# One total order of single steps instead of rows of a schedule, with folded scale and bias, and one subtraction of layer 2 on GpSimd

## The edit

The rows are replaced by one list of single steps, ORDER, that covers the whole run. Each engine walks it and takes its own kinds. Accumulator banks (five for all but the transposes and the taps, instead of four for layers 1 to 3) and ring slots are given out in the list's order to whatever comes next. Semaphores count the kind of a step instead of its place in a row. Around the turn from image 0 to image 1 the list reads:

The core of the diff:

```diff
-AHEAD = SLOTS // HT - 1
-RES = 3
+RES = 2
+BANKS = 5
...
-                    if it[0] == "take":
-                        wait_past(pool, ticked, 2 * UNITS * ib)
-                        pool.wait_ge(a_step, A_STEPS * (ib + 1))
-                        for u in range(AHEAD):
-                            gather(u, ib)
-                    if it[0] == "blend" and it[1] + AHEAD < UNITS and it[2] == 0:
-                        gather(it[1] + AHEAD, ib)
...
-                        pool.tensor_tensor(tick[:, p:p + 1], tick[:, 0:1], tick[:, 0:1], ALU.add).then_inc(ticked, 1)
...
+                if it[0] == "gather":
+                    _, i, u, q = it
+                    h, k = u // TAPS, u % TAPS
+                    if (u, q) == (0, 0):
+                        pool.wait_ge(tabled[i], table_dmas(i))
+                        pool.wait_ge(a_step, A_STEPS * nth(("positions", i)))
+                    for t in (2 * q, 2 * q + 1):
+                        n = HT * (UNITS * i + u) + t
+                        if t % 2 == 0 and n >= SLOTS:
+                            b = (n - SLOTS) // HT
+                            pool.wait_ge(blended, 6 * nth(("blend", b // UNITS, b % UNITS, q)))
...
+                elif it[0] == "exlow":
+                    _, i, h, m = it
+                    cols = slice(h * HALF, (h + 1) * HALF)
+                    pool.wait_ge(ex_high, nth(("exhigh", i, h, m)))
+                    pool.tensor_tensor(xs[1][:, m, cols], slot(("exval", i, h, m)), xs[0][:, m, cols].bitcast(fp32),
+                                      ALU.subtract).then_inc(ex_low, 1)
```

The scale of layer 0's last product is multiplied into its weights once (two sets of transposes), and its bias is added together with x by VectorE; the bias of layer 1 becomes one more row of the correlation's weights. With the scale and the bias gone, the high and the low part of layers 0 and 1 are made without a finished value in between:

```diff
-                        act.activation(res[:, (KC * h + m) % RES, :], res[:, (KC * h + m) % RES, :], ACT.Relu,
-                                       bias=col(L0_B3 + m)).then_inc(res_relu, 1)
-                        act.wait_ge(res_relu, n)
-                        act.activation(x1[0][:, m, PADK + HR * h:PADK + HR * (h + 1), :],
-                                       res[:, (KC * h + m) % RES, :].rearrange("p (a b) -> p a b", b=W),
-                                       ACT.Copy).then_inc(x1_high, 1)
+                    act.activation(x1[0][:, m, PADK + HR * h:PADK + HR * (h + 1), :],
+                                   grid_rows(res[:, (2 * KC * i + KC * h + m) % RES, :]),
+                                   ACT.Relu).then_inc(x1_high, 1)
...
+                elif kind == "mixhigh":
+                    act.wait_ge(mix_done, nth(("mixB", i, h, m)))
+                    act.activation(xs[0][:, m, h * HALF:(h + 1) * HALF], at_bank(("mixA", i, h, m))[:],
+                                   ACT.Relu).then_inc(mix_high, 1)
...
+                elif kind == "mixlow":
+                    dve.wait_ge(mix_high, nth(("mixhigh", i, h, m)))
+                    dve.scalar_tensor_tensor(xs[1][:, m, cols], at_bank(("mixA", i, h, m))[:], 0.0,
+                                             xs[0][:, m, cols].bitcast(fp32), ALU.max,
+                                             ALU.subtract).then_inc(mix_low, 1)
```

More of the change, by code:

```diff
@@ L44 @@
[L44 to L95, removed]
@@ L98, in row_items @@
[L98 to L128, removed]
@@ L131, in build_schedule @@
[L131 to L152, removed]
@@ L155, in build_prologue @@
[L155 to L177, removed]
@@ L180 @@
[L180 to L200, removed]
@@ L203, in wait_past @@
-def wait_past(eng, sem, value):
-    if not (isinstance(value, int) and value <= 0):
-        eng.wait_ge(sem, value)
+ORDER = """
+conv1.0.0 res.0.0.1 conv1.0.1 mid.0.0 taps.0.0 mid.0.1 taps.0.1 tapped.0.0 taps.0.2 tapped.0.1 midT.0.0 tapped.0.2
+pixels.0.0 shift.0 table.0.0 midT.0.1 positions.0 conv1.1.0 pixels.0.1 table.0.1 mid.1.0 taps.1.0 gather.0.0.0
+midT.1.0 xload.2.0 conv1.1.1 gather.0.0.1 mid.1.1 gather.0.1.0 pixels.1.0 weigh.0.0.0 midT.1.1 w3turn taps.1.2
+taps.1.1 w3scale xload.2.1 gather.0.1.1 weigh.0.0.1 conv1.2.0 blend.0.0.1 weigh.0.1.0 gather.0.2.0 tapped.1.1
@@ new lines, in ordinals, with nth, over @@
+def ordinals():
+    seen, nth = {}, {}
+    for it in ORDER:
+        seen[it[0]] = seen.get(it[0], 0) + 1
+        nth[it] = seen[it[0]]
+    return nth
+NTH = ordinals()
+def nth(*items):
+    return max(NTH[it] for it in items)
+def over(kind, *key):
+    return [(kind, *key, m) for m in range(KC)]
+BANK_OF = {"conv1": "mid", "midT": "pixels", "taps": "tapped", "shift": "positions", "turnw": "splitlow",
+           "w3turn": "w3scale", "w3back": "w3s",
+           "gram": "copies", "mixA": "mixlow", "corrT": "gslow", "red": "redval", "cvA": "cvval", "out0": "xsum"}
@@ new lines, in gives_back, with assign @@
+def gives_back(it):
+    if it[0] == "ex":
+        return ("exval", it[1], *it[3:]) if it[2] == 2 else ("final", it[1], *it[3:])
+    return (BANK_OF[it[0]], *it[1:])
+def assign(count, users):
+    place, before, free, uses = {}, {}, list(range(count)), [0] * count
+    ends = {}
+    for it in ORDER:
+        if it in users:
+            b = free.pop(0)
+            place[it], before[it] = b, uses[b]
+            uses[b] += 1
+            ends[users[it]] = b
+        if it in ends:
+            free.append(ends[it])
+    return place, before
@@ new lines, with slot_stores @@
+BANK, BANK_USES = assign(BANKS, {it: gives_back(it) for it in ORDER if it[0] in BANK_OF or it[0] == "ex"})
+BANK_USER = {(BANK[it], BANK_USES[it]): it for it in BANK}
+RING_OF = {"redval": "redlow", "cvval": "cvlow", "exval": "exlow", "final": "store"}
+SLOT, SLOT_USES = assign(RING, {it: (RING_OF[it[0]], *it[1:]) for it in ORDER if it[0] in RING_OF})
+SLOT_USER = {(SLOT[it], SLOT_USES[it]): it for it in SLOT}
+def slot_stores(slot, uses):
+    return sum(SLOT_USER[slot, n][0] == "final" for n in range(uses))
@@ L275, in conv_seq_kernel @@
             offb_t = sb("offb_t", [P, OFFS], stack=early)
+            w3_s = sb("w3_s", [P, C], stack=early)
             mid = sb("mid", [P, HW], stack=early)
@@ new lines, in conv_seq_kernel, with at_bank, table_dmas @@
+        BORDERS = 7 + 2
+        RETURNED = {"mid": mid_done, "pixels": pixels_done, "tapped": tapped_done, "positions": a_read,
+                    "splitlow": low_done, "copies": copies_done, "mixlow": mix_low, "gslow": gsT_low,
+                    "w3scale": w3_scaled, "w3s": w3_done, "redval": red_value, "cvval": cv_value, "exval": ex_value, "xsum": res_summed}
+        def at_bank(it):
+            return bank[BANK[it]]
+        def table_dmas(image):
+            return 16 * (5 if image < 2 else 4)
@@ new lines, in group_loads, with finals, corr_before, corr_after @@
+        def group_loads(group):
+            return 16 * len([s for s in SPLITS if s[3] == group])
+        def finals(it):
+            return len([f for f in ORDER if f[0] == "final" and f[2] == it[2] and NTH[f] <= NTH[it]])
+        def corr_before(it):
+            return sum(corr_steps(e) for e in ORDER[:ORDER.index(it)])
+        def corr_after(it):
+            return corr_before(it) + corr_steps(it)
+        def corr_steps(it):
+            return CORR_STEPS[it[0]][it[3] if it[0] == "win" else 0] if it[0] in CORR_STEPS else 0
@@ new lines, in slot, with wait_slot @@
+        def slot(it):
+            return ring[:, SLOT[it], :]
+        def wait_slot(eng, it):
+            if SLOT_USES[it]:
+                last = SLOT_USER[SLOT[it], SLOT_USES[it] - 1]
+                if last[0] == "final":
+                    eng.wait_ge(stored[SLOT[it]], 16 * slot_stores(SLOT[it], SLOT_USES[it]))
+                else:
+                    low = {"redval": red_low, "cvval": cv_low, "exval": ex_low}[last[0]]
+                    eng.wait_ge(low, nth((RING_OF[last[0]], *last[1:])))
@@ L392, in _, with rows_of, grid_rows @@
+        def rows_of(h):
+            return slice(1 + HR * h, 1 + HR * (h + 1))
+        def grid_rows(v):
+            return v.rearrange("p (a b) -> p a b", b=W)
         @block.sync
@@ L471, in _ @@
+            for n in range(RING):
+                sp.wait_ge(stored[n], 16 * slot_stores(n, len([k for k in SLOT_USER if k[0] == n])))
         @block.gpsimd
@@ L546, in product, with take, conv_taps @@
                 return pe.matmul(ps, w[1], a[0], start=False, stop=stop)
+            def take(it):
+                if BANK_USES[it]:
+                    last = gives_back(BANK_USER[BANK[it], BANK_USES[it] - 1])
+                    if last[0] == "final":
+                        pe.wait_ge(final_done[last[2]], finals(last))
+                    else:
+                        pe.wait_ge(RETURNED[last[0]], nth(last))
+                return at_bank(it)
+            def conv_taps(layer, h, ps, taps):
+                for k in taps:
+                    row, col = HR * h + k // 3, k % 3
+                    last = product(ps[:], [wc[layer][p][:, k, :] for p in range(2)],
+                                   [hp[p][:, row:row + HR, col:col + W] for p in range(2)], k == 0, k == TAPS - 1)
+                return last
             pe.wait_ge(ld_first, 32)
             pe.wait_ge(ident_done, 1)
```

(181 more changed lines are left out.)

969 lines of the change are left out of this document (509 added, 460 removed).

## The program it belongs to

```python
# layer 0: bottleneck with a deformable 3x3 convolution (128 channels inside)
out = relu(bn1(conv1x1(x)))
offset = conv3x3(out)                      # 18 offsets for each pixel
out = deform_conv3x3(out, offset)          # 9 taps, each bilinear from 4 gathered pixels
x1 = relu(bn3(conv1x1(relu(bn2(out)))) + x)
# layer 1: 5x5 local self correlation, l2-normed, joined with x1, then a 1x1 convolution
gs = l2norm([sum_c x1[y+dy, x+dx] * x1[y, x] for dy, dx in 5x5])
x2 = relu(W @ concat(x1, gs) + b)
# layers 2 and 3: 1x1 reduce, 3x3 conv, 1x1 expand, added to the input, relu
x3 = relu(bn(w3 @ relu(bn(conv3x3(relu(bn(w1 @ x2)))))) + x2)
out = relu(bn(w3 @ relu(bn(conv3x3(relu(bn(w1 @ x3)))))) + x3)
```

## The kernel as it stood

| | before |
|---|---|
| median of 3 runs | 678.29 us (675.65 to 683.2) |
| the profiled execution, its own time | 677.83 us |
| its span | 676.0 us |
| mean granted TensorE clock | 0.95 of full speed |
| TensorE matmul busy | 587.0 us (87%) |
| VectorE busy | 438.7 us (65%) |
| ScalarE busy | 372.6 us (55%) |
| GpSimd busy | 357.7 us (53%) |

### Its profile

One profiled execution on the slowest core, in us unless ns is written; L12 is line 12 of the kernel. 1 busy time (PEld: TensorE's weight loads), 2 busy tenths in 40 slices (PEclk: granted clock), 3 DMA queues, 4 the chain that ended last, 5 costly groups with the idle time before them and its releaser, 6 DMA issues.

```text
span 676.0 us, 8371 instructions
## 1 busy us (share of the span) xinstructions
PE 587.0 (87%) x2560; PEld 425.2 (63%) x2560; DVE 438.7 (65%) x1287; ACT 372.6 (55%) x762; POOL 357.7 (53%) x453
## 2 busy tenths in 40 slices
PE   6948884568979979999799799999798899999988
PEld 2645562228747656788476476886565677977766
DVE  3257699764987788349887774588867855452322
ACT  3235364653755486556555775565656955444632
POOL 2288888845588888304888886037888800000000
PEclk9969988578989999999989999999899899999989
DMA  8689996626256776552567667514567623000003
GB/s 304 216 236 348 373 350 205 185 83 199 79 144 192 199 216 191 168 184 63 137 184 198 193 194 215 188 33 120 166 196 203 196 69 129 28 1 0 1 0 125
DMA packets 46951, 110.05 MB, mean 163 GB/s; under 512 B 6575, under 2 KB 14831, under 8 KB 46778
## 3 DMA queue, kind: packets, MB, share of 16 engines
q0 software_dynamic: 23040, 75.52, 37.8%
q1 hardware_dynamic: 23866, 34.00, 14.5%
HBM read 96.94 MB, written 12.55 MB: 162 GB/s over the span
## 4 chain that ended last, share of the span: by engine, by line
PE 41%; POOL 32%; DVE 8%; issue 8%; DMA 6%; ACT 5%; SPq 0%; ACTq 0%; DVEq 0%; POOLq 0%
POOL patch L512 26%; PE bank L544 11%; PE bank L546 10%; PE bank L545 10%; POOL tick L510 6%; PE bank L663 3%; DVE samp L1041 3%; PE bank L699 2%; PE bank L709 2%; DMA patch<-patch_table,idx_all 2%; DMA patch<-patch_tables,idx_all 2%; ACT ring L804 2%; PE bank L561 1%; DMA res<-in_x 1%; PE bank L689 1%
## 5 line engine op out<-in xcount | busy, mean ns | idle before, releaser
L1041 DVE SCALAR_TENSOR_TENSOR samp<-patch,wgt_all,samp 128x128 f32<-128x128 f32 x864 | 237.8, 345 | 54.6 <-ACT samp L839 53.5
L512 POOL DMA_INDIRECT patch<-patch_tables,idx_all x216 | 217.3, 1006 | 49.1 <-issue 34.4
L839 ACT ACTIVATE samp<-patch,wgt_all 128x128 f32<-128x128 f32 x288 | 102.1, 395 | 90.1 <-DMA patch<-patch_tables,idx_all 53.6
L510 POOL TENSOR_TENSOR tick<-tick 1x1 f32<-1x1 f32 x144 | 58.4, 406 | 107.9 <-DVE samp L1041 81.5
L699 PE MATMUL bank<-sampT,w 128*128 128x512 f32 x144 | 81.1, 649 | 4.8 <-ACT sampT L845 4.8
L512 POOL DMA_INDIRECT patch<-patch_table,idx_all x72 | 76.2, 1058 | 16.8 <-issue 12.2
L689 PE MATMUL bank<-ident_r,samp 128*128 128x128 f32 x288 | 48.5, 295 | 35.6 <-DVE samp L1041 35.6
L689 PEld LDWEIGHTS bank<-ident_r,samp 128*128 128x128 f32 x288 | 36.7, 151 | 59.4 <-DVE samp L1041 52.4
L804 ACT ACTIVATE ring<-bank,prm 128x512 f32<-128x512 f32 x64 | 44.2, 701 | 45.0 <-PE bank L546 23.1
L1063 DVE TENSOR_TENSOR xs_low<-ring,xs_high 128x512 fp32r<-128x512 f32 x64 | 43.2, 688 | 30.1 <-ACT xs_high L808 30.1
L544 PE MATMUL bank<-x_high,l1w_high 128*128 128x512 f32 x128 | 56.7, 443 | 0.7 <-ACT ring L804 0.7
(11 more groups left out here) (166 smaller groups left out, 1191.0 us busy)
## 6 DMA issues: line engine op xcount, KB each, us to landing
res<-in_x SPq DMA_DIRECT2D x32, 256.0 KB, 3.9
out_y<-ring SPq DMA_DIRECT2D x32, 256.0 KB, 2.1
xa<-in_x SPq DMA_DIRECT2D x7, 1024.0 KB, 10.5
patch<-patch_tables,idx_all POOLq DMA_INDIRECT x216, 3.7
patch_tables<-midT SPq DMA_DIRECT2D x11, 256.0 KB, 8.9
patch<-patch_table,idx_all POOLq DMA_INDIRECT x72, 5.6
xa<-in_x SPq DMA_DIRECT2D x4, 256.0 KB, 5.2
xa<-in_l1wt SPq DMA_DIRECT2D x1, 1024.0 KB, 15.1
```

Of the source, the lines that this page charges most:

```text
L510: pool.tensor_tensor(tick[:, p:p + 1], tick[:, 0:1], tick[:, 0:1], ALU.add).then_inc(ticked, 1)
L512: pool.indirect_dma_start(patch[:, n % SLOTS].rearrange("p a c -> p (a c)"), None, table, bass.IndirectOffsetOnAxis(ap=idx_all[:, ib, e:e ...
L839: act.activation(samp[:, u % 2, t, :], patch[:, n % SLOTS, 0, :], ACT.Copy, scale=wgt_all[:, ib, (HT * h + t) * TAPS + k, 0:1]).then_inc(w ...
L1041: dve.scalar_tensor_tensor(o_, g_, w_, o_, ALU.mult, ALU.add).then_inc(blended, 1)
```

## Measured

The kernel now needs 2.5% less time.

The changed kernel takes 664.31 us in the median of 10 runs (658.73 to 669.46), the kernel before 681.13 us in 10 runs beside it; the ratio is 0.9754, with a 95% interval of 0.971 to 0.9799. So it is 2.5% faster, 21 us above the predicted 643 us and inside the predicted range.

What follows compares the result with a forecast made beforehand. The prediction took TensorE to bound the kernel and summed 676 - 27 - 9 - 3 = 637 us, then gave back 6 us for 643 us, with 80% between 618 and 674 us.

Steps and rivals of the forecast that it cites:

- 27 us of early idle time: First 200 us, 54.7 us of TensorE idle time: gathers running from one image into the next remove about half, 27 us.
- 9 us of later: Remaining 476 us, holding 34.3 us of TensorE idle time: about a quarter, 9 us, goes.
- 3 us by a better clock: Stretch of 120 to 200 us, granted a clock of 0.82: denser work takes another 3 us off busy time.
- 6 us given back for GpSimd's part and other waits: 6 us added back for GpSimd's subtractions holding layer 3 up, the slower last image and waits in a fixed order.
- TensorE bounds the kernel: Whole kernel: matmuls busy 587.0 of 676.0 us, so all other work can cost at most 89.0 us.
- Layer 3's wait for GpSimd's result: Layer 3: held up by a subtraction behind a blocked gather or a gather behind a subtraction; within the 6 us.
- The strongest way to the other side: Order fits other durations; three steady images give back some 12 us each, about 688 us; slower by over 1%: 0.13.

## Looking back

### Why the prediction was wrong

**The cause of the measured outcome.** The kernel is 2.5% faster because two parts of the change gain about as much each and a third takes one of the two away. With the new order alone (its banks and buffers included, subtractions on VectorE, ScalarE's extra passes put back) the kernel takes 0.9785 of the time before. The folding of scale and bias, which shortens ScalarE's part of the chains in layers 0 and 1, brings it to 0.9532, 650 us. Layer 2's subtractions on GpSimd bring it back to 0.9754, 664 us. The last two were measured in either setting, and they add up: with the passes put back, GpSimd's part costs 0.019 instead of 0.022, and beside GpSimd's part the folding brings 0.023 instead of 0.025.

**In the prediction's terms.** It forecast 676 - 27 - 9 - 3 + 6 = 643 us: gains of 39 us from the new order (27 us of early idle time, 9 us of later, 3 us by a better clock), 6 us given back for GpSimd's part and other waits, and nothing for the folding. Measured, the new order alone gained about 15 us (0.0215 of 681 us), GpSimd's part cost 14 us and the folding gained 16 us. So the step that failed most is the size of the order's gain, and next the price of GpSimd's part; that the time still came out within 21 us of 643 us is luck, since a gain that the sum did not hold made good for GpSimd's part. The sum also starts at the span of one execution, 676.0 us, 5 us below the median of 681.13 us.

**Right: TensorE bounds the kernel, and the gain lies in its idle time.** It fell from 89.0 to 74.3 us. Two thirds of that, 10.0 us, came in the first 200 us, where the prediction had most of it.

**Wrong: 6 us given back for GpSimd's part and other waits.** The prediction set the 58.4 us of ticks (the tiny additions that go) against 22 to 44 us of subtractions that come, and took GpSimd to have less to do. Its busy time rose from 357.7 to 381.5 us. Moving the subtractions alone to VectorE saved 14 us (650.13 against 664.31 us; 0.0222 of 681 us is 15 us). The size of the subtraction was right, 40.7 us in all. What failed is the account of engine time. A median tick took 0.18 us and all but hid in the 0.3 us between two gathers, so taking it away gave GpSimd next to nothing. In the kernel before two gathers with a tick between them look like this, and two in the changed kernel like the lines behind it:

```profile
49.38 0.95 POOL L512 DMA_INDIRECT patch<-patch_table,idx_all  x1 [0.30 <-issue]
50.34 0.18 POOL L510 TENSOR_TENSOR tick<-tick 1x1 f32<-1x1 f32 x1
50.67 0.96 POOL L512 DMA_INDIRECT patch<-patch_table,idx_all  x1 [0.15 <-issue]
```

```profile
48.80 0.95 POOL L568 DMA_INDIRECT patch<-patch_table,idx_all  x1 [0.30 <-issue]
50.06 0.95 POOL L568 DMA_INDIRECT patch<-patch_table,idx_all  x1 [0.30 <-issue]
```

And the subtractions cost VectorE's time as well: single blends took up to 6.3 us beside them, and never more than 0.42 us without. The 21 us that VectorE was spared came back on its blends, 259.4 us busy instead of 237.2.

Gathers standing in line are at most a part of it: with VectorE subtracting and GpSimd merely waiting in the same places, the kernel took 652.62 us, 0.959 with an interval of 0.9517 to 0.9663. Layer 3's wait for GpSimd's result, which the prediction had named, is there: TensorE waited 6.3 us for it, and 0.6 us for the same values where VectorE made them. By the traces that is 5.7 of the 9.6 us by which TensorE's idle time differs (74.3 against 64.7 us). But a loss does not need it: GpSimd subtracting constants that nobody reads was enough to lose all of the gain, 681.34 us. How much of the 14 us goes through the blends, how much through later gathers and how much through layer 3's wait is open, since that last run slowed the blends less and took more of GpSimd's time.

**Wrong, and the largest error: half of the early idle time, 27 us, goes.** 10.0 us went, and with VectorE doing the subtractions no more than that (54.7 to 46.6 us), so GpSimd's part is not why. From 120 to 200 us it fell by 9.9 us: the first blend of image 1 began at 151.1 us instead of 170.5 us, close behind the last ones of image 0. But from 60 to 120 us it rose by 2.8 us. Until image 0 has been gathered the list gives TensorE little to do, and the last of its 72 gathers was issued at 143.5 us instead of 133.6 us. The bulk of layer 1 did not start sooner: 72 of image 0's 96 correlation matmuls ran from 168.5 us on, where all 96 of the kernel before ran from 154.6 us on. Why image 0's gathers came later was not tested.

**Wrong by half: a quarter of the later idle time, 9 us, goes.** It went from 34.3 to 29.6 us, 4.7 us. The last image's first correlation began at 568.4 us instead of 573.7 us, so all that lies ahead of it, the early part and the steady images, won 5.3 us by the traces, and the last image, which runs alone, 6.1 us.

**Open: another 3 us off the matmuls by a better clock, from 120 to 200 us.** There the granted clock went from 0.82 to 0.84, but from 60 to 120 us it went from 0.94 to 0.82, and in the two traces the matmuls took 3.3 us more in all. These traces are no fair pair for it: the profiled execution of the changed kernel had the lowest mean clock of its twelve, 0.941 with a median of 0.953, and fifteen executions of the kernel before had a median of 0.945. So over all executions the clock rose a little. For the same reason the trace without GpSimd's part (mean clock 0.957, matmuls 581.5 us instead of 590.3) overstates what that part cost: the spans lie 18.4 us apart, the medians 14.2 us.

**Missing: a term for the folding.** The prediction spoke of order and GpSimd only. The 64 passes of ScalarE that folding scale and bias had removed, put back at 0.60 to 0.63 us each, cost 16 us (680.74 against 664.31 us), though ScalarE is idle half of the time: each stands in a chain from one product to the next, ahead of the high part and the low part.

**The strongest way to the other side** was that an order fitted to other durations loses what it gains. It did not happen as a whole, but the order proved touchy: holding back the first three to six units of the next image at each turn cost 61 us (725.34 us).

The Trainium skill's "SBUF — State Buffer", section "SBUF: two separate sides", says that VectorE and GpSimd share one pair of ports, that a VectorE instruction with two SBUF inputs and a GpSimd instruction that reads SBUF lock each other out for a whole instruction, and that the loser blocks. The traces agree: the blends have two SBUF inputs, and the longest took 6.327 us beside GpSimd's subtractions and 0.416 us without them. It was one of these seven, beside a run of six subtractions (VectorE's line, then GpSimd's):

```profile
382.31 7.97 DVE L1129 SCALAR_TENSOR_TENSOR samp<-patch,wgt_all,samp 128x128 f32<-128x128 f32 x7
```

```profile
381.02 7.46 POOL L576 TENSOR_TENSOR xs_low<-ring,xs_high 128x512 fp32r<-128x512 f32 x6
```

The 6.3 us are several of the 1.3 us subtractions, so the loser here waited for more than one. The Trainium skill's "GPSIMD Engine Reference", section "4.1 Engine selection", calls GpSimd about two times slower for elementwise work with two inputs; here it is 1.302 against 0.686 us, 1.9 times.

### What to carry to other kernels

Before moving elementwise work to an engine with idle time, look at whose instructions run beside it: here 41 us on GpSimd freed 21 us of VectorE and cost it as much in stalled blends, and the kernel 14 us. A pass on an idle engine can still be worth its time when it stands between two products: count chains, not only busy shares. When a change has several parts, take each part away with the others in place and with them gone; a gain of 2.5% here was 2.2% from the order and 2.5% from the folding, less 2.2% for GpSimd's part.

### What the runs showed of the hardware

A gather's instruction on GpSimd was long beside VectorE's blends as well. In the changed kernel half take up to 0.95 us, but this one took 6.20 us (GpSimd's timeline, then VectorE's in the same stretch):

```profile
58.44 0.95 POOL L568 DMA_INDIRECT patch<-patch_table,idx_all  x1 [2.33 <-DVE samp L1129]
59.69 6.20 POOL L568 DMA_INDIRECT patch<-patch_table,idx_all  x1 [0.31 <-issue]
```

```profile
58.69 6.38 DVE L1129 SCALAR_TENSOR_TENSOR samp<-patch,wgt_all,samp 128x128 f32<-128x128 f32 x24
64.98 0.30 DVE L1011 TENSOR_TENSOR pos<-bank,offb_t 128x144 f32<-128x144 f32 x1
```

24 blends in a row run from 58.69 to 65.07 us, and the gather ends at 65.89 us, about one usual gather after them. That the blends held it is the plain reading of these lines; no run takes them away. The mean of the first image's 72 gathers is 1237 ns and that of the other 216 is 1138 ns, beside a median of 950 ns in both.

In the kernel before, some ticks were long in the same way: the view of their line gives 0.184 us for the median and 4.313 us for the longest of them.

```profile
L510 POOL TENSOR_TENSOR tick<-tick x144: 182/184/4313, 28.7 to 539.3; 1x1 f32<-1x1 f32 x144
```

So over half of the 58.4 us that the page of before shows for 144 ticks is more than their median explains: 144 times 0.184 us is 26.5 us. The rest was probably waiting, which went over to the gathers when the ticks went: the mean of those 216 gathers rose from 1006 to 1138 ns, and without GpSimd's subtractions it was 1181 ns.
